# The last loads and stores of a decoder layer divided at partition 96

### Which function is being tuned?

```python
x = x + attn(layernorm(x))                      # 16 heads of 32, causal
x = x + cross_attn(layernorm(x), ctx)           # 361 keys per sequence
# the feed-forward part
scores = softmax(xt @ gate_w.T)
_, idx = top_k(scores + gate_b, 2)
weights = take_along_axis(scores, idx)
dw = zeros((T, E)).at[arange(T)[:, None], idx].add(weights)
h = silu(einsum('td,eid->tei', xt, W1)) * einsum('td,eid->tei', xt, W3)
y = einsum('tei,edi,te->td', h, W2, dw)
z = silu(xt @ Ws1.T) * (xt @ Ws3.T) @ Ws2.T
return x + y + z                                # 8 x 100 x 512, float32
```

### Which lines change?

The eight loads and four stores of the last part now cover partitions 0 to 95 (W = 96). Partitions 96 to 99 are moved by transfers of their own: one load for each choice, with all eight sequences, and two stores, each of four sequences, on ScalarE's queue. The loads are issued for choice 0 first (the small one, then the four pairs), then for choice 1 in the same order; before, they alternated between the choices. VectorE's additions keep their shape and order, and the first for each choice also waits for that choice's small load.

```diff
--- before.py
+++ after.py
@@ -326,6 +326,7 @@
         ht_lo = sem("ht_lo")
         down_mm = sem("down_mm")
         y_out = sem("y_out")
+        edge_in = [sem(f"edge_in{i}") for i in range(2)]
         sums_in = [[sem(f"sums_in{i}_{c}") for c in range(B // 2)] for i in range(2)]
         added = sem("added")
         stored = sem("stored")
@@ -413,6 +414,7 @@
         xn_at = {u: i for i, u in enumerate(x_units)}
 
         SHARED_FIRST = 5
+        W = 96
 
 
         pieces, piece_at = [], {}
@@ -703,17 +705,21 @@
             sp.wait_ge(s_lo, KD + 1)
             sp.dma_start(raw13[:, 2 * W13:3 * W13], w13_d[2]).then_inc(raw13_in, 16)
 
+
+            def load_sums(i):
+                rows_of = ys_d[B * T * i:B * T * (i + 1), :].rearrange("(t b) d -> t b d", b=B)
+                sp.dma_start(sums[i][W:T, :, :], rows_of[W:T, :, :]).then_inc(edge_in[i], 16)
+                for c in range(B // 2):
+                    sp.dma_start(sums[i][0:W, 2 * c:2 * c + 2, :], rows_of[0:W, 2 * c:2 * c + 2, :]).then_inc(sums_in[i][c], 16)
+
             for i in range(2):
                 sp.wait_ge(y_stored[i], 16 * (NT // 2))
-            for c in range(B // 2):
-                for i in range(2):
-                    sp.dma_start(sums[i][:, 2 * c:2 * c + 2, :],
-                                 ys_d[B * T * i:B * T * (i + 1), :].rearrange("(t b) d -> t b d", b=B)[:, 2 * c:2 * c + 2, :]
-                                 ).then_inc(sums_in[i][c], 16)
+            load_sums(0)
+            load_sums(1)
             for c in (1, 3):
                 sp.wait_ge(added, c + 1)
-                sp.dma_start(out_d[2 * c:2 * c + 2, :, :].rearrange("b t d -> t b d"), x[:, 2 * c:2 * c + 2, :]).then_inc(stored, 16)
-            sp.wait_ge(stored, 16 * 4)
+                sp.dma_start(out_d[2 * c:2 * c + 2, 0:W, :].rearrange("b t d -> t b d"), x[0:W, 2 * c:2 * c + 2, :]).then_inc(stored, 16)
+            sp.wait_ge(stored, 16 * 6)
 
         @block.gpsimd
         def _(pool):
@@ -1073,7 +1079,9 @@
             y_high(NT - 1, 1, NT // 2 - 1)
             for c in (0, 2):
                 act.wait_ge(added, c + 1)
-                act.dma_start(out_d[2 * c:2 * c + 2, :, :].rearrange("b t d -> t b d"), x[:, 2 * c:2 * c + 2, :]).then_inc(stored, 16)
+                act.dma_start(out_d[2 * c:2 * c + 2, 0:W, :].rearrange("b t d -> t b d"), x[0:W, 2 * c:2 * c + 2, :]).then_inc(stored, 16)
+                act.wait_ge(added, c + 2)
+                act.dma_start(out_d[2 * c:2 * c + 4, W:T, :].rearrange("b t d -> t b d"), x[W:T, 2 * c:2 * c + 4, :]).then_inc(stored, 16)
 
         @block.vector
         def _(dve):
@@ -1458,6 +1466,8 @@
             dve.wait_ge(sdn_out, B)
 
             def add_sums(i, c):
+                if c == 0:
+                    dve.wait_ge(edge_in[i], 16)
                 dve.wait_ge(sums_in[i][c], 16)
                 return nc.vector.tensor_tensor(x[:, 2 * c:2 * c + 2, :], sums[i][:, 2 * c:2 * c + 2, :], x[:, 2 * c:2 * c + 2, :],
                                                ALU.add)
```

### What did one profiled run look like?

How to read it: one execution, slowest core, us unless ns; L and a number is a source line. 1 busy time by engine, 2 the same in 40 slices (tenths; PEclk the granted TensorE clock), 3 DMA queues, 4 the chain that set the end, 5 groups by cost and what they waited for, 6 DMA issues and landing times.

```text
span 720.0 us, 11480 instructions
## 1 busy us (share of the span) xinstructions
PE 622.2 (86%) x3515; PEld 532.3 (74%) x3515; DVE 517.8 (72%) x1066; ACT 448.1 (62%) x1230; POOL 183.2 (25%) x183
## 2 busy tenths in 40 slices
PE   4869999968898878999999999998798989999960
PEld 3768888857896777888888888886685967777740
DVE  4756866788666575777787777777755798889834
ACT  3448877868665354666667676766552178889820
POOL 0230200135102843013130404010521124454410
PEclk9969999998899986999999999999578999999995
DMA  8836543376339375346464655564377512232236
GB/s 267 245 94 182 151 111 81 116 190 130 79 88 224 99 206 139 89 121 173 114 171 120 179 128 150 136 160 117 148 296 247 225 39 89 88 105 99 87 106 227
DMA packets 44518, 104.69 MB, mean 145 GB/s; under 512 B 13642, under 2 KB 16714, under 8 KB 43314
## 3 DMA queue, kind: packets, MB, share of 16 engines
q1 hardware_dynamic: 38270, 82.60, 41.3%
q0 software_dynamic: 5632, 20.62, 9.1%
q10 hardware_dynamic: 564, 0.82, 0.3%
HBM read 71.65 MB, written 32.37 MB: 144 GB/s over the span
## 4 chain that ended last, share of the span: by engine, by line
PE 52%; DVE 15%; ACT 10%; issue 9%; DMA 8%; POOL 2%; ACTq 1%; DVEq 1%; SPq 1%; POOLq 0%
PE bank L1474 21%; PE scores L1474 14%; PE bank L1591 7%; PE bank L1560 5%; ACT probs L904 4%; DVE probs L1181 4%; DVE rowmax L1162 3%; ACT oT L915 2%; DMA sums<-results_by_choice 2%; DVE probsT_lo L1172 2%; DMA stage<-in_xwk 2%; PE scores L1547 2%; DMA pk<-qk_scratch_lo 1%; ACTq L580 1%; DMA rows_by_choice<-xn_late 1%
## 5 line engine op out<-in xcount | busy, mean ns | idle before, releaser
L904 ACT ACTIVATE probs<-scores,negmax 100x100 f32<-100x100 f32 (+1 forms) x256 | 112.6, 456 | 19.9 <-DVE negmax L1165 17.8
L1172 DVE TENSOR_TENSOR probsT_lo<-bank,probsT_hi 128x400 fp32r<-128x400 f32 (+1 forms) x128 | 70.8, 570 | 30.7 <-ACT probsT_hi L894 30.0
L1181 DVE TENSOR_SCALAR probs<-probs,rowrec 100x100 f32<-100x100 f32 (+1 forms) x256 | 84.8, 395 | 2.3
L1560 PE MATMUL bank<-ident,probs 100*128 100x100 f32 (+2 forms) x512 | 67.2, 266 | 18.4 <-DVE probs L1181 13.1
L894 ACT ACTIVATE probsT_hi<-bank 128x400 fp32r<-128x400 f32 (+1 forms) x128 | 61.5, 502 | 28.3 <-PE bank L1560 27.4
L1560 PEld LDWEIGHTS bank<-ident,probs 100*128 100x128 f32 (+2 forms) x512 | 56.9, 154 | 28.9 <-DVE probs L1181 19.1
L1162 DVE TENSOR_REDUCE rowmax<-scores 100x4 f32<-100x400 f32 (+1 forms) x64 | 71.0, 1110 | 3.2 <-PE scores L1537 3.2
L1474 PE MATMUL bank<-cx,xwk 128*128 128x362 f32 x360 | 70.5, 347 | 2.9 <-issue 2.7
L1474 PE MATMUL bank<-xwv,cx 128*128 128x512 f32 (+1 forms) x264 | 67.9, 407 | 0.2 <-POOL cx L778 0.2
L1474 PEld LDWEIGHTS bank<-cx,xwk 128*128 128x128 f32 x360 | 62.7, 200 | 5.9 <-issue 5.5
L915 ACT ACTIVATE oT<-bank,xbv 32x100 f32<-32x100 f32 x128 | 43.0, 336 | 35.6 <-PE bank L1591 34.4
(11 more groups left out here) (293 smaller groups left out, 1645.4 us busy)
## 6 DMA issues: line engine op xcount, KB each, us to landing
kp<-k_scratch_hi SPq DMA_DIRECT2D x32, 362.0 KB, 5.2
raw<-in_w SPq DMA_DIRECT2D x8, 1024.0 KB, 8.5
stage<-in_ctx POOLq DMA_DIRECT2D x16, 362.0 KB, 3.6
k_scratch_hi<-knat SPq DMA_DIRECT2D x16, 362.0 KB, 2.5
k_scratch_lo<-knat SPq DMA_DIRECT2D x16, 362.0 KB, 3.1
kp<-k_scratch_lo SPq DMA_DIRECT2D x16, 362.0 KB, 6.7
raw<-in_w SPq DMA_DIRECT2D x8, 512.0 KB, 9.2
qk_scratch_hi<-nat_hi SPq DMA_DIRECT2D x8, 400.0 KB, 2.4
```

The costliest lines, as they stand in the source:

```text
L904: last = nc.scalar.activation(P[:, j, probs_col(n):probs_col(n) + src.shape[-1]], src, ACT.Exp, bias=nb[:, j:j + 1], scale=SCALE, accum_ou ...
L1172: nc.vector.tensor_tensor(PT[1][0:kc, c, :], bank[4 + ci % 2][0:kc, 0:4 * T], PT[0][0:kc, c, :], ALU.subtract).then_inc(pt_lo, 1)
L1181: last = nc.vector.tensor_scalar(P[:, j, c0:c0 + width], P[:, j, c0:c0 + width], rr[:, j:j + 1], None, ALU.mult)
L1560: last = nc.tensor.transpose(bank[4 + ci % 2][0:kc, T * j:T * (j + 1)], P[:, j, probs_col(n) + 128 * c:probs_col(n) + 128 * c + kc], ident ...
```

### How long did it take before?

| what | value |
| --- | --- |
| median of 3 executions | 723.9 us (722.1 to 724.16) |
| the profiled execution | 721.79 us |
| its span | 720.0 us |
| instructions in the span | 11480 |
| PE, DVE, ACT, POOL busy | 86%, 72%, 62%, 25% |
| DMA, mean over the span | 145 GB/s |
| DMA's part in the chain that ended last | 8%, of which sums<-results_by_choice 2% |

### What was predicted before the run?

The prediction took transfers to bound the part after the last expert tile, then VectorE from 704.8. Gains of 2.2 us at the last addition and 0.6 at the last store made 2.8, so 721.2 us, range 719.7 to 723.3.

### What happened to the run time?

About level: a run takes 0.49% more time than it did.

The changed kernel took 727.22 us (median of 14) against 722.58 us for the kernel before (median of 14). The measured ratio of the two is 1.0049, 95% interval 1.0029 to 1.0070: it is slower by about 3.5 us. The two medians alone lie 4.6 us apart, which is inside that interval. The profiled execution took 728.14 us with a span of 726.2 us, against 721.79 and 720.0.

What follows compares the result with a forecast made beforehand.

Steps and rivals of the forecast that it cites:

- That 100 partitions use ten of the sixteen engines, and 96 all of them: Loads after the last expert tile: share 0.63 to 0.64 read as ten engines; 96 divides by sixteen.
- That the rate would rise by 1.6 times: Transfers after the last expert tile: 96 partitions should move at about 1.6 times the old rate, 411 GB/s from 703.
- 0.5 us for the two small transfers: Wait before the second addition: 0.5 us added for the four-partition transfers, which a few engines carry, giving 704.8.
- That VectorE bounds once the second addition has its data: From 704.8: seven additions of 1.23 us with 0.04 between, 8.9 us, until 713.7; 2.2 us gained.
- That the last store is 0.6 us shorter: At the end: 24 KB instead of 40 for each engine, 0.6 us less at 26 GB/s.
- The way named for a slower end: Loads of 96 partitions stay at 257 GB/s, second addition waits until about 707.7: 725.0 us; slower by over 0.3%, chance 0.07.
- the main sum: Whole kernel: 2.2 us gained at the last addition and 0.6 us at the last store, 2.8 us, so 721.2 us.

### Why was the prediction wrong?

**The main cause.** The kernel ended slower because the second addition, from which VectorE works without a gap to the end, got its data at 14.5 us after the first issue instead of 6.7. Its load now stands behind all four pairs of choice 0 and behind both loads of four partitions (64 KB each), which delay it by 3.3 us. Taken one after the other: with the order alone changed the second addition started at 12.3 us; the changed kernel with its two small loads left out, so with loads of 96 partitions in the new order, had it at 11.2; and with the small loads it was 14.5. Seen from the end of the last addition, 19.3 us before: the order +1.4, 96 partitions -1.1, the small loads +3.3, which makes 22.9. The divided stores lengthened the tail, from the last addition to the end of the span, from 4.1 to 5.0 us. Sum 4.45 us in the profiles, and 3.5 us (2.1 to 5.1) in the timed executions.

These shares hold for that sequence only, as the order and the small loads work together. With the loads still divided and the old order put back, the last addition ended at 19.1 us, so that in the divided kernel the new order costs 3.8 us. In the old order the small loads delayed the first addition by 3.6 us, but the faster pairs behind them made that up. Either of two edits removes the measured loss: the ratio to the kernel before was 0.9978 (0.9942 to 1.0013) with the order put back and 0.9996 (0.9968 to 1.0025) with the small loads left out, both intervals apart from the changed kernel's 1.0029 to 1.0070.

**That 100 partitions use ten of the sixteen engines, and 96 all of them: right.** The DMA share went from 0.64 to 1.0, a ratio of 1.6, which is sixteen to ten. This is the rule of the Trainium skill, "DMA: Bandwidth & Descriptors", section "Why a DMA increments its semaphore by 16 and not by 1", which names both sizes: the number of engines is the largest up to 16 that divides the outer dimension on both sides of the transfer. The trace agrees by its shares.

**That the rate would rise by 1.6 times: the first step that failed.** It took the engines for the limit, though a share says how many are occupied and not what each moves. With the small loads left out, all sixteen were busy (share 1.03) and 239 GB/s moved; 100 partitions in the same order had 0.64 and 221. The forecast put 411 there. It had the second addition's data 7.7 us after the first issue, ahead of what it added for the small loads; it measured 11.2 without them. The 428 GB/s that made it plausible were a stretch with loads of 128 partitions. In the old order, the same tensor was loaded at 225 GB/s with 100 partitions and at 280 with 96; widened to 128 partitions the loads ran at 305 and then 422 with no store beside them. So neither the tensor that is read nor the size of its pieces is the cap: the rate follows the partitions that a transfer covers, and also the order of the loads (280 and 239 for 96). The Trainium skill, "SBUF — State Buffer", section "Door 1: The DMA port swizzle (why `[64,N]` ≈ `[32,N]`)", has partitions 0 to 63 on eight of the sixteen ports into SBUF and 64 to 127 on the other eight, at 27.2 GB/s a port. By that page of the Trainium skill, 64 of 96 rows would go through one half, 218 GB/s, which allows 326 GB/s in all (an estimate from the page). The direction agrees; the measured 239 to 280 are lower, and what takes the rest was not tested.

**0.5 us for the two small transfers: the second failed step.** They cost the second addition 3.3 us, the first some 1.1 us and the second 2.2. While the second one was under way the engines were busy for 0.95 of the time and moved 147 GB/s, and the loads around it landed 3.8 us apart instead of 1.6. When their four rows were written to partitions 0, 4, 8 and 12 instead of 96 to 99, the second addition started at 12.8 us instead of 14.5. By the same section of "SBUF — State Buffer" in the Trainium skill, 96 to 99 lie on one port and the other four on four, and a transfer to partitions 0 to 3 measured 27.6 GB/s. Here 64 KB in the 2.2 us of the second load are 30 GB/s, close to it. By the same page of the Trainium skill the pair would take about 4.8 us (an estimate: 131 KB over 27.2 GB/s); the delay measured for the pair, 3.3 us, is less. That one way into SBUF holds them is thus shown only in part: the spread rows still cost 1.6 us.

**That VectorE bounds once the second addition has its data: right.** Seven additions ran back to back in 8.40 us, where 8.9 had been put. This is why a late second operand counts in full: nothing behind it had room to catch up. The miss of the two steps above is 6.3 us at the second addition (forecast 8.2 us after the first issue, measured 14.5): 3.5 from the rate and 2.8 from the small loads.

**That the last store is 0.6 us shorter: wrong in sign.** With the stores alone divided, the additions stayed in place and the tail grew from 4.1 to 4.85 us. The end then moved 89 GB/s at a share of 0.34, and 159 at 0.47 before. The forecast took bytes for each engine at 26 GB/s; what moved last, at 48 GB/s in all, was mostly the 96-partition store itself (61 of the last 69 packets). Whether it is slow alone or held up by the small store beside it stays open.

**The way named for a slower end had the main transfers nearly right.** It kept 96 partitions at 257 GB/s, had the second addition 11.1 us after the first issue (measured without the small loads: 11.2) and came to 725.0 us. It had only some tenths for small transfers and so lacked most of their 3.3 us. A slower end had a chance of 0.07, and the range ended at 723.3 us and left it out. A slip of 0.1 us in the main sum (723.9 less 2.8 is 721.1, not 721.2) changes nothing.

### What carries over to other kernels?

A higher DMA share says that more engines are occupied, not that more data moves: here, with the loads in one order, the share rose by 1.6 times and the rate by 1.08. A load widened to 128 partitions, 28 of them thrown away, was faster than one of 100 or of 96. A remainder of a few neighbouring partitions was dear for its bytes (64 KB delayed the queue by 2.2 us): try widening the main transfer before cutting off a rest. And where two streams of data meet in one operation, load their first parts first: loading all of one ahead of the other cost 1.4 us with the undivided loads and 3.8 us with the divided ones.

### What did the runs show that I had not expected?

- Loads of 96 partitions kept sixteen engines busy at 239 GB/s with one choice after the other, and at 280 with the choices in turn; loads of 128 partitions from the same tensor, in turn, moved 422 at the same share.
- A load of 64 KB into four neighbouring partitions delayed the loads behind it, which go mostly to other partitions, by 2.2 us.
- In its old order the divided load was no loss: the first addition came 3.6 us later (8.19 us against 4.61), and the last ended 0.2 us earlier (19.13 against 19.31).
